# State of a gated graph network turned by transposing DMA instead of TensorE, with a rearranged start

**Profile.** The page is one execution under the profiler, slowest core; times in us unless marked ns, Lnnn a source line. Parts: engine busy times, 40 slices in busy tenths (PEclk is TensorE's granted clock), DMA queues, the critical chain, the costliest instruction groups (busy, mean ns, idle before and its releaser), DMA issues.

```text
span 1195.8 us, 17382 instructions
## 1 busy us (share of the span) xinstructions
PE 1145.8 (96%) x5750; PEld 835.7 (70%) x5750; DVE 884.1 (74%) x2020; ACT 687.2 (57%) x1263; POOL 521.2 (44%) x522
## 2 busy tenths in 40 slices
PE   5788999999999999999999999999999999998997
PEld 4676677777777776786777777777767767676554
DVE  5978678598777887688785987778876868855545
ACT  5537564566647575475655766375754856544443
POOL 1633564345541475325652355424653146523332
PEclk9999999999999999999999999999999999999999
DMA  9235200171003500045000620026000430000000
GB/s 316 72 106 180 67 1 2 39 238 41 2 1 114 190 15 1 1 154 164 1 1 25 215 78 1 1 92 209 18 1 1 150 97 1 1 1 19 1 1 18
DMA packets 40056, 78.76 MB, mean 66 GB/s; under 512 B 4768, under 2 KB 23200, under 8 KB 39968
## 3 DMA queue, kind: packets, MB, share of 16 engines
q1 hardware_dynamic: 38864, 76.60, 19.7%
q10 hardware_dynamic: 1104, 1.05, 0.3%
HBM read 73.44 MB, written 4.19 MB: 65 GB/s over the span
## 4 chain that ended last, share of the span: by engine, by line
PE 85%; DVE 8%; ACT 3%; issue 2%; DMA 1%; POOL 0%; SPq 0%; DVEq 0%; ACTq 0%
PE bank L811 21%; PE bank L663 19%; PE bank L665 18%; PE bank L664 18%; PE bank L669 7%; DVE stats L1088 1%; PE bank L679 1%; DMA adj_rows<-in_adj_dram 1%; DVE gru_work L1225 1%; DMA adj_rows<-in_adjT_dram 1%; DVE edges L1130 1%; DVE gn_lo L1237 1%; DVE gru_work L1218 1%; ACT gru_work L1030 0%; DVE h L1232 0%
## 5 line engine op out<-in xcount | busy, mean ns | idle before, releaser
L1327 POOL TENSOR_TENSOR gru_work<-gru_work,h 128x512 f32<-128x512 f32 x80 | 104.6, 1308 | 371.3 <-ACT gru_work L1030 371.3
L811 PE MATMUL bank<-edges,gn_hi 128*128 128x512 fp8e4 x640 | 244.0, 381 | 3.9 <-DVE gn_lo L1237 3.8
L811 PE MATMUL bank<-edges,gn_lo 128*128 128x512 fp8e4 x640 | 242.8, 379 | 0.0
L663 PE MATMUL bank<-adjT_hi,fn_hi 128*128 128x512 f32 x384 | 157.4, 410 | 4.0 <-DVE adjT_lo L1136 1.6
L665 PE MATMUL bank<-adjT_lo,fn_hi 128*128 128x512 f32 x384 | 150.4, 392 | 0.0
L664 PE MATMUL bank<-adjT_hi,fn_lo 128*128 128x512 f32 x384 | 150.0, 391 | 0.0
L1300 POOL TENSOR_TENSOR rstd<-vareps,neghalf 128x4 f32<-128x4 f32 (+1 forms) x90 | 96.9, 1077 | 110.8 <-DVE vareps L1098 109.6
L811 PEld LDWEIGHTS bank<-edges,gn_hi 128*128 128x128 f16 x640 | 62.5, 98 | 89.0 <-issue 27.7
L1335 POOL TENSOR_TENSOR h_lo<-h,h_hi 128x512 fp32r<-128x512 f32 x80 | 113.7, 1421 | 6.7
L663 PE MATMUL bank<-h_hi,w_hi 128*128 128x512 f32 x240 | 104.2, 434 | 5.3 <-DVE gn_lo L1237 3.4
L811 PEld LDWEIGHTS bank<-edges,gn_lo 128*128 128x128 f16 x640 | 62.9, 98 | 61.5 <-issue 0.3
(11 more groups left out here) (130 smaller groups left out, 2699.5 us busy)
## 6 DMA issues: line engine op xcount, KB each, us to landing
adj_rows<-in_adj_dram SPq DMA_DIRECT2D x64, 512.0 KB, 3.6
adj_cols<-in_adjT_dram SPq DMA_DIRECT2D x58, 512.0 KB, 3.7
xb<-in_x_dram SPq DMA_DIRECT2D x16, 256.0 KB, 5.1
out_dram<-xb SPq DMA_DIRECT2D x16, 256.0 KB, 3.0
hid<-in_adjT_dram SPq DMA_DIRECT2D x2, 512.0 KB, 11.2
gru_work<-in_W_dram ACTq DMA_DIRECT2D x2, 256.0 KB, 6.3
adj_rows<-in_adjT_dram SPq DMA_DIRECT2D x1, 512.0 KB, 8.1
sig_or_convT<-in_adjT_dram SPq DMA_DIRECT2D x1, 512.0 KB, 12.1
```

The source lines that it names most:

```text
L663: pe.matmul(ps, wh, mh, start=start, stop=False)
L811: last = pe.matmul(P_S[c][:, :], piece[:, m, :], edges[:, g % 2, m, half(c)], start=(m == 0 and piece is gn_hi), stop=(m == KT - 1 and pie ...
L1327: pool.tensor_tensor(z_t[:, c, :], z_t[:, c, :], h[:, half(c)], ALU.mult).then_inc(old_part_done, 1)
```

**Old kernel.**

| | before |
|---|---|
| median of three | 1199.03 us (1198.79 to 1200.47) |
| profiled execution, its own time | 1197.59 us |
| its span | 1195.8 us |
| TensorE busy | 1145.8 us (96%), 5750 matmuls |
| VectorE busy | 884.1 us (74%) |
| ScalarE busy | 687.2 us (57%) |
| GpSimd busy | 521.2 us (44%) |
| moved by DMA | 78.76 MB, queue share 19.7% |
| chain that ended last | TensorE 85%, VectorE 8%, ScalarE 3% |
| TensorE's clock | full in nearly all of the span |

**Computes.**

```python
h = relu(layernorm(x)); x = x + mlp(adj @ h)          # 128 -> 512 -> 128, rmsnorm and silu inside, bias b1
h = relu(layernorm(x)); x = x + graph_conv(h, adj)
h = relu(layernorm(x)); x = x + (adj @ (h @ weight) + bias)
h = relu(layernorm(x)); x = x + L3(h, adj, nodemask)

def L3(x, adj, mask):
    A = (adj != 0)
    h = x
    for l in range(5):
        m = h @ weight[l]
        agg = einsum('bij,bid->bjd', A, m)
        h = gru_cell(agg, h)          # r, z: sigmoid; n: tanh; h = (1 - z) * n + z * h
    return h * mask[..., None]
```

**Change tried.** In graphs 0 to 6, after steps 0 to 3, the state is no longer turned by TensorE. ScalarE and VectorE write its two fp16 parts from SBUF, unturned, into the buffer of n, and SyncE issues a transposing DMA for each half and part (16 a graph), 112 in all. The gather takes all upper parts of its four tiles first and then the lower ones, with a wait of its own for each. Graph 7, and the last step of every graph, keep the transposes of TensorE. In graph 0, the loads of the MLP's weights and of b1 move from ScalarE's queue to SyncE's, behind the columns of the adjacency; b1 is added in PSUM by two matmuls ahead of each MLP product, where VectorE added it before, and the square and the norm read PSUM. All lists of steps are written anew.

```diff
 SP_ORDER (graphs 1 to 5; the others alike)
-    "-1 store 1, 1 cols 7, 1 rows 5, 0 mask, 2 x 0, 2 x 1, 2 cols 0, 2 cols 1, 1 rows 6, 1 rows 7",
-    "2 rows 0, 2 rows 1, 2 rows 2, 2 cols 2, 2 cols 3, 2 rows 3, 2 cols 4, 2 rows 4, 2 cols 5",
-    "0 store 0, 2 cols 6",
+    "1 rows 4, 2 x 0, 2 x 1, 1 rows 5, 1 rows 6, 0 hT 0 0 0, 0 hT 0 0 1, 2 cols 0, 1 rows 7",
+    "0 hT 0 1 0, 0 hT 0 1 1, 0 hT 1 0 0, 0 hT 1 0 1, 0 hT 1 1 0, 0 hT 1 1 1, 0 hT 2 0 0",
+    "0 hT 2 0 1, 0 hT 2 1 0, 0 mask, 0 hT 2 1 1, 0 hT 3 0 0, 0 hT 3 0 1, 2 rows 0, 0 hT 3 1 0",
+    "0 hT 3 1 1, 2 rows 1, 2 cols 1, 2 rows 2, 2 cols 2, 2 cols 3, 2 rows 3, 2 cols 4, 2 cols 5",
+    "2 cols 6, 2 cols 7, 0 store 0, 0 store 1",
...
 PE_ORDER, a part of the new list
+    "1 root 0, 1 gather 1 1 2, 1 gather 1 1 3, 0 in 3 1, 1 conv 1 0, 0 agg 4 0 0, 1 convT 1 0",
+    "0 agg 4 0 1, 0 hT 3 1, 1 root 1, 1 conv 1 1, 0 hn 4 0, 0 rh 4 0, 0 zh 4 0, 1 convT 1 1",
+    "0 agg 4 1 0, 0 agg 4 1 1, 0 r 4 0, 0 z 4 0, 0 in 4 0, 1 gather 2 0 0, 1 gather 2 0 1",
...
+        h16 = n_t.rearrange("p c n -> p (c n)").bitcast(F16).rearrange("p (c a n) -> p c a n", c=NC, a=2)
...
+            def turn_state(g, s, c, part):
+                if g == B - 1:
+                    return
+                done, dst = ((h16_hi_done, gn_hi), (h16_lo_done, gn_lo))[part]
+                sp.wait_ge(done, nth(done, g, 2 * s + c + 1))
+                sp.dma_start(dst[:, tiles(c), :], h16[:, c, part, :], transpose=True
+                             ).then_inc(gn_in[2 * c + part], 16)
...
             def mlp1(f, t):
...
+                if f == 0:
+                    pe.wait_ge(b1_ready, 2)
+                    if t >= 4:
+                        pe.wait_ge(hid_normed, t - 3)
+                    if t % 4 == 3:
+                        pe.wait_ge(ag_lo_done, 1)
+                    pe.matmul(mlp1_bank(f, t)[:, :], share, b1_hi, start=True, stop=False)
+                    pe.matmul(mlp1_bank(f, t)[:, :], share, b1_lo, start=False, stop=False)
...
             def gru_gather(g, s, part, c):
+                by_dma = s > 0 and g < B - 1
...
-                pe.wait_ge(gn_lo_done, nth(gn_lo_done, g, 2 * s + part + 1))
-                for m in range(part * TC, (part + 1) * TC):
-                    for piece in (gn_hi, gn_lo):
+                if not by_dma:
+                    pe.wait_ge(gn_lo_done, nth(gn_lo_done, g, 2 * s + part + 1))
+                for k, piece in enumerate((gn_hi, gn_lo)):
+                    if by_dma:
+                        pe.wait_ge(gn_in[2 * part + k], nth(gn_in[2 * part + k], g, 16 * s))
+                    for m in range(part * TC, (part + 1) * TC):
...
             def state_turn(g, s, c):
+                if s < L - 1 and g < B - 1:
+                    return
...
         @block.scalar
-            act.dma_start(raw[:, O_W1:O_W1 + H], t_in["W1"]).then_inc(mlp_w_in, 16)
-            act.dma_start(raw[:, O_W2:O_W2 + HB * D].rearrange("p (b d) -> p b d", b=HB),
-                          t_in["W2"].rearrange("(b p) d -> p b d", p=P)).then_inc(mlp_w_in, 16)
-            for dst, name in ((b1_b, "b1"), (rms_b, "rms")):
-                act.dma_start(dst[:, :], t_in[name].partition_broadcast(P)).then_inc(mlp_b_in, 16)
...
             def nodes_hi(g, s, c):
+                if g < B - 1:
+                    act.wait_ge(h_new, nth(h_new, g, 2 + 2 * s + c + 1))
+                    act.activation(h16[:, c, 0, :], h[:, half(c)], ACT.Copy, scale=HSCALE
+                                   ).then_inc(h16_hi_done, 1)
+                    return
...
             def nodes_lo(g, s, c):
+                if s < L - 1 and g < B - 1:
+                    dve.wait_ge(h16_hi_done, nth(h16_hi_done, g, 2 * s + c + 1))
+                    dve.scalar_tensor_tensor(h16[:, c, 1, :], h[:, half(c)], HSCALE, h16[:, c, 0, :],
+                                             ALU.mult, ALU.subtract).then_inc(h16_lo_done, 1)
```

More of the change, by code:

```diff
@@ L24 @@
     "0 x 0, 0 x 1, 0 cols 0, 0 cols 1, 0 cols 2, 0 cols 3, 0 cols 4, 0 cols 5, 0 cols 6, 0 cols 7",
[5 rows of a table removed]
[7 rows of a table added]
 ]
 SP_ORDER = [
-    "-1 store 1, 1 cols 7, 1 rows 5, 0 mask, 2 x 0, 2 x 1, 2 cols 0, 2 cols 1, 1 rows 6, 1 rows 7",
-    "2 rows 0, 2 rows 1, 2 rows 2, 2 cols 2, 2 cols 3, 2 rows 3, 2 cols 4, 2 rows 4, 2 cols 5",
-    "0 store 0, 2 cols 6",
[5 rows of a table added]
 ]
 SP_TAIL = [
-    "7 cols 7, 7 rows 5, 5 store 1, 7 rows 6, 6 mask, 7 rows 7, 6 store 0, 6 store 1, 7 mask",
-    "7 store 0, 7 store 1",
[6 rows of a table added]
 ]
 PE_HEAD = [
[32 rows of a table removed]
[33 rows of a table added]
 ]
 PE_ORDER = [
[20 rows of a table removed]
[20 rows of a table added]
 ]
 PE_TAIL = [
[30 rows of a table removed]
[30 rows of a table added]
 ]
 ACT_HEAD = [
[28 rows of a table removed]
[28 rows of a table added]
 ]
 ACT_ORDER = [
[2 rows of a table removed]
[2 rows of a table added]
     "1 square 1, 0 hT 0 1, 1 sigmoid 0, 1 sigmoid 1, 1 square 2, 1 square 3, 0 agg 1 0, 1 hidT 0",
[12 rows of a table removed]
[12 rows of a table added]
 ]
 ACT_TAIL = [
[21 rows of a table removed]
[21 rows of a table added]
 ]
 DVE_HEAD = [
[37 rows of a table removed]
[36 rows of a table added]
 ]
 DVE_ORDER = [
[19 rows of a table removed]
[19 rows of a table added]
 ]
 DVE_TAIL = [
[24 rows of a table removed]
[24 rows of a table added]
 ]
 POOL_HEAD = [
[11 rows of a table removed]
[11 rows of a table added]
 ]
 POOL_ORDER = [
[3 rows of a table removed]
[3 rows of a table added]
     "0 zh 2 1, 0 split 3 0, 0 split 3 1, 1 power 1 1, 1 skip 0, 1 skip 1, 1 power 2 0, 0 zh 3 0",
[1 row of a table removed]
[1 row of a table added]
     "0 zh 4 1, 1 power 4 0, 1 power 4 1, 1 split 0 0",
@@ L510, in adj_preln_kernel @@
         hid_done = sem("hid_done", KT)
-        hid_biased = sem("hid_biased", KT)
+        b1_hi_done = sem("b1_hi_done", 0)
+        b1_ready = sem("b1_ready", 0)
+        hid_biased = sem("hid_biased", KT, 0)
         squared = sem("squared", KT)
@@ L530, in adj_preln_kernel @@
         h0_turned = sem("h0_turned", 2)
-        gn_hi_done = sem("gn_hi_done", 2 * L)
-        gn_lo_done = sem("gn_lo_done", 2 * L)
+        gn_hi_done = sem("gn_hi_done", 2)
+        h16_hi_done = sem("h16_hi_done", 2 * (L - 1))
+        h16_lo_done = sem("h16_lo_done", 2 * (L - 1))
+        gn_in = [sem(f"gn_in{i}", 16 * (L - 1)) for i in range(4)]
+        gn_lo_done = sem("gn_lo_done", 2)
         h_new = sem("h_new", 2 * L + 2)
@@ L547, in adj_preln_kernel @@
         old_part_done = sem("old_part_done", 2 * L)
-        h_turned = sem("h_turned", 2 * L)
+        h_turned = sem("h_turned", 2)
         out_done = sem("out_done", 2)
@@ L559, in applied @@
             return (0, 0, None, 1, 0)[j] * parts(f, 1) + c + 1
+        b1_hi, b1_lo, share = h_hi[:, 0:H], h_lo[:, 0:H], h_hi[:, H:H + P]
         def mlp1_bank(f, t):
-            return bank[t % 3] if f == 0 else P_F[(2, 0, 2, 0, 2, 0, 0, 2)[t]]
+            return bank[(0, 1, 2, 5)[t % 4]] if f == 0 else P_F[(2, 0, 2, 0, 2, 0, 0, 2)[t]]
         def hidT_bank(f, t):
@@ L631, in store, with load_mlp_weights @@
                              xb[:, g % 3, tiles(c), :]).then_inc(out_stored, 16)
+            def load_mlp_weights(f):
+                sp.dma_start(raw[:, O_W1:O_W1 + H], t_in["W1"]).then_inc(mlp_w_in, 16)
+                sp.dma_start(raw[:, O_W2:O_W2 + HB * D].rearrange("p (b d) -> p b d", b=HB),
+                             t_in["W2"].rearrange("(b p) d -> p b d", p=P)).then_inc(mlp_w_in, 16)
+                for dst, name in ((b1_b, "b1"), (rms_b, "rms")):
+                    sp.dma_start(dst[:, :], t_in[name].partition_broadcast(P)).then_inc(mlp_b_in, 16)
             def load_weights(f):
@@ L650, in load_weights @@
                        t_in["WlT"].rearrange("l e d -> e l d"))
-            run(SP_HEAD, SP_ORDER, SP_TAIL, {"x": load_x, "weights": load_weights, "cols": load_cols, "rows": load_rows,
-                           "mask": load_mask, "store": store})
+            run(SP_HEAD, SP_ORDER, SP_TAIL, {"x": load_x, "mlpw": load_mlp_weights, "weights": load_weights, "cols": load_cols, "rows": load_rows,
+                           "mask": load_mask, "store": store, "hT": turn_state})
             sp.wait_ge(out_stored, nth(out_stored, B, 0))
@@ L710, in mlp1 @@
                     pe.wait_ge(h_new, nth(h_new, f - 1, 2))
+                if f == 0:
[6 more added lines that the diff above has]
+                    pe.matmul(mlp1_bank(f, t)[:, :], share, b1_lo, start=False, stop=False)
                 pe.wait_ge(ag_lo_done, nth(ag_lo_done, f, 1 if t < TC else 2))
                 if f == 0:
-                    if t >= 3:
-                        pe.wait_ge(hid_biased, t - 2)
+                    pass
                 elif t == 7:
@@ L719, in mlp1 @@
                 ns = slice(t * P, (t + 1) * P)
-                product(mlp1_bank(f, t)[:, :], (ag_hi[:, ns], ag_lo[:, ns]), w(O_W1, H), True, True
```

(62 more changed lines are left out.)

**Predicted.** It took TensorE to bound the steady state. From 1199 us, less 24.6 us for turns and 5 us at the start, plus 7 us of new waits, it reached 1176 us, 8 times in 10 between 1162 and 1200 us.

**Outcome.** Change in run time: +1.1%.

The changed kernel takes 1212.51 us (median, 1211.01 to 1213.62), the kernel before on the same chip 1198.91 us: 1.0113 times as long, 95% interval 1.0097 to 1.0129. It is slower by 13.6 us; forecast were 23 us less.

What follows compares the result with a forecast made beforehand.

Steps and rivals of the forecast that it cites:

- TensorE bounds the steady state, and VectorE has 30 us to spare: From 310 to 440 us TensorE is busy 129.41 of 130 us, so work taken off it shortens the span.
- 56 turns at 0.44 us, 24.6 us: Half-state turns removed from TensorE in 7 graphs, 4 steps: 0.35 us each plus 0.09 us at the next weight load.
- About 3 us for a transposing DMA: Between the fp16 parts and the gather, 128 KB transposed lands in about 3 us, taken from a plain 256 KB transfer.
- 7 us of new waits: Added DMA latency before the gathers, tightest at step 4 (7.2 us against about 8.7 us): 7 us over 28 steps.
- The start gains 5 us: At the start, eight b1 additions leave VectorE (5.5 us) and columns stop sharing DMA with MLP weights: 5 us gained.
- The strongest way to the other side: 1212 us: Transposing DMAs take about 6 us, each of 28 steps waits 1.3 us more: 36 us added; chance of slower 0.19.

**Why the prediction was wrong.**

**The main cause.** In graphs 1 to 5 the rewritten VectorE list puts the variance of the last norm behind 1.2 us of other work and two adjacency splits directly beside the two small GpSimd operations that follow from it. One of these, 128x4, then takes 2.23 us instead of 0.20, the other 1.98 us instead of 1.01. The normed state comes late, and TensorE stands for 2.55 us in each of five graphs, 12.7 us in all; at three of the five borders its granted clock was then near half for 3.5 to 3.8 us, which costs some 1.7 us each (an estimate from its clock, 0.51 to 0.55). With only this stretch of VectorE's list reordered, the changed kernel took 1193.4 us instead of 1212.5, 19 us less. With the same stretch spoiled in the kernel before, that took 1215.8 us instead of 1198.9; there TensorE's waits for the normed state grew by 5.4 us and those for h, late behind the same splits, by 8.4 us. So the order is shown as the cause; how much of the harm is the late variance and how much the stretched operations, no run separates. It does not hang on the transposing DMA: with it left out altogether, 1206.8 us remained, and the wait for the normed state was as long.

This order is 19 us of the 36 us between the forecast of 1176 us and the measured time. The other 17 us remain with this order put right. About 9 of them are waits of TensorE beyond the 7 us that the forecast allowed, and about 4 are missing up to graph 0's end, where 8.5 us were forecast (5 at the start and 3.5 for eight turns) and 4.2 came; the rest is open.

The Trainium skill, GPSIMD Engine Reference, section Specifications, says that GpSimd's SBUF interfaces are shared with VectorE, with contention where a VectorE instruction has two SBUF inputs or runs in a two-port mode. The trace agrees as far as it goes: at all five borders the split adjT_lo and h, which both read two SBUF tiles, and the conversion of edges ran one behind the other beside the long operation. At the border looked at, the last of them ended at 535.71 us and the long operation at 535.76 us. No run here separates the three. Nor does every such neighbour stretch a GpSimd operation: in the kernel before, the one of 1.01 us, from 532.06 us on, had a VectorE multiplication of two SBUF tiles beside it from 532.56 us on.

**"TensorE bounds the steady state, and VectorE has 30 us to spare."** From this the prediction took it that work taken off TensorE shortens the span and that VectorE cannot hold it up. This step failed. It was true of before: TensorE was busy for 129.4 of 130 us. But it read 30 us of spare time as room for any order. What counted was when VectorE did a thing: in the changed kernel it still had 33.6 us to spare in the same stretch (96.4 us busy), and TensorE waited 4.4 us of it. The prediction took the turns and the start from the diff, and passed over the fact that every list had been written anew: the new order was put at nothing, and at this one place it cost 19 us.

**"56 turns at 0.44 us, 24.6 us."** The price holds by the trace of the kernel before. Of the 21 turns of the state over two graphs, 14 stand ahead of a product: the next start comes 0.35 to 0.36 us later, and the product behind takes 0.31 to 0.32 us to the next one instead of 0.23. The other seven stand ahead of another turn, which starts 0.43 to 0.44 us later. Both ways that is 0.44 us, 24.6 us for 56 (an estimate; no run took the turns out and left all else in place).

**"About 3 us for a transposing DMA."** Right: it landed in 2.4 to 2.5 us (median), 4.6 us at most. The Trainium skill, Advanced Engine Details and Errata, section X-Bar Transpose (TRN2), says that transposing DMAs are as fast as regular ones. Here 128 KB transposed landed in 2.4 us and 256 KB plain to memory in 2.5 us in the median; sizes and targets differ, so no run here shows the rates to be the same.

**"7 us of new waits."** As a direct price it holds: leaving the DMA out gave back 5.7 us. But latency is also paid in order, and for that the 7 us were too little. The old lists with the DMA turn waited 62 us for landings and took 1259.2 us. The new ones avoid that by moving MLP products and turns ahead of gathers, where TensorE stands for up to 1.1 us at a time, in part for its own product on its way through ScalarE. Moving two such places back cost 14.7 us. This hidden price is the main reason why even the kernel with VectorE's order put right gains only 6 us. From graph 0's last state to graph 6's, 48 turns went, 21.1 us by the price above, and with that order put right this part is only 1.4 us shorter than before (840.8 us instead of 842.2). TensorE's waits in it are 19.2 us, 37 in number, instead of 8.1 us, 8 in number. A wait costs some 0.16 us more than its idle time, as a product lasts 0.39 us and the next one starts after 0.23 us; so these waits make up about 16 us of the missing 20 (an estimate), and some 4 us stay open.

**"The start gains 5 us."** The direction was right: the first new state of graph 0 was written at 128.3 us instead of 136.6, 8.3 us earlier. At the graph's end 5.1 us were left, though eight turns, 3.5 us by the price above, had gone there as well. No run took the start alone, so its size stays open.

**"The strongest way to the other side: 1212 us."** The time is the one measured, by chance; the mechanism isn't. It took DMAs of 6 us and 1.3 us of waits in every step; they landed in 2.4 us, and the loss was at the graphs' borders. The range ended at 1200 us and had no room for it.

**What to carry to other kernels.**

Where a diff rewrites the order on every engine, read each list at the places where one engine's small result releases another, and count that as a change of its own: an engine with spare time can still hand over late. Long VectorE operations are best kept away from a small GpSimd operation on the chain. A turn by DMA frees TensorE, but its 2.4 us have to be covered by other work, and that work then meets its own waits.

**What the runs showed of the hardware.**

A GpSimd multiplication of at most four columns took 0.20 us in the median and 2.23 us at most in the same kernel; in the five longest cases VectorE ran a split, h and the conversion of edges beside it without a pause. A transposing DMA of 128 KB from SBUF to SBUF held the issuing queue for 1.19 to 1.26 us and landed 2.4 to 2.5 us after its start (medians of the upper and the lower parts; 4.6 us at most). An idle time of 2.6 us was followed by a granted clock of 0.53 over 3.5 us, so that a wait cost more than its own length; this happened at three of five like places, and at the other two the clock stayed full.
